# Seven of eight phases joined into two blocks, with the next phase's loads in the last round

**Profiler page.** One profiled execution on the slowest core, in us unless ns is written; L12 is line 12 of the kernel. 1 busy time (PEld: TensorE's weight loads), 2 busy tenths in 40 slices (PEclk: granted clock), 3 DMA queues, 4 the chain that ended last, 5 costly groups with the idle time before them and its releaser, 6 DMA issues. The chain is left out here.

```text
span 1741.0 us, 47602 instructions
## 1 busy us (share of the span) xinstructions
PE 1575.5 (90%) x17010; PEld 1262.4 (73%) x17010; DVE 1135.7 (65%) x2712; ACT 965.6 (55%) x1878; POOL 610.2 (35%) x613
## 2 busy tenths in 40 slices
PE   7979686996799999999999999999996996887998
PEld 5645564674478888888888888888885675665666
DVE  5656474563668778778777777787783774775444
ACT  4445353432477777777777777777773333443432
POOL 3431463112833434434434434334331432431000
PEclk9989898998799999999999999999998997998999
DMA  1120112002435545455454454454441001001100
GB/s 45 32 61 1 52 40 88 19 23 60 112 77 132 128 124 127 123 131 121 124 133 118 123 128 124 124 129 124 124 112 33 16 17 44 23 26 62 44 18 19
DMA packets 101948, 137.49 MB, mean 79 GB/s; under 512 B 27480, under 2 KB 71769, under 8 KB 101342
## 3 DMA queue, kind: packets, MB, share of 16 engines
q1 hardware_dynamic: 96374, 132.95, 30.1%
q10 hardware_dynamic: 5480, 3.27, 0.7%
HBM read 46.97 MB, written 10.49 MB: 33 GB/s over the span
## 5 line engine op out<-in xcount | busy, mean ns | idle before, releaser
L1994 DVE TENSOR_REDUCE xattn_part_max<-xattn_ring 128x1 f32<-128x400 f32 (+1 forms) x1024 | 518.0, 566 | 180.1 <-PE xattn_ring L2115 171.3
L1905 ACT ACTIVATE xattn_expo<-xattn_ps_b 128x512 f32<-128x512 f32 (+1 forms) x832 | 442.9, 603 | 105.2 <-PE xattn_ps_b L2138 101.7
L2138 PE MATMUL xattn_ps_b<-xattn_q_block,xattn_k_block 104*128 104x256 f32 (+1 forms) x1664 | 343.1, 300 | 2.2 <-DVE xattn_q_block L2006 1.5
L2115 PE MATMUL xattn_ring<-xattn_k_hi,xattn_q_bd_r 128*128 128x400 f32 (+1 forms) x1024 | 323.0, 376 | 7.6 <-DVE xattn_part_max L1994 6.6
L2138 PEld LDWEIGHTS xattn_ps_b<-xattn_q_block,xattn_k_block 104*128 104x128 f32 (+1 forms) x1664 | 279.5, 185 | 42.0 <-issue 18.2
L1812 POOL TENSOR_TENSOR xattn_k_lo<-xattn_k_full,xattn_k_hi 128x400 fp32r<-128x400 f32 (+1 forms) x128 | 133.7, 1045 | 473.4 <-ACT xattn_k_full L1877 468.7
L2153 PE MATMUL xattn_ps_o<-xattn_expo,xattn_v 128*32 128x128 f32 x6656 | 208.3, 274 | 0.0
L2115 PEld LDWEIGHTS xattn_ring<-xattn_k_hi,xattn_q_bd_r 128*128 128x128 f32 x1024 | 171.8, 190 | 30.3 <-issue 15.8
L2153 PEld LDWEIGHTS xattn_ps_o<-xattn_expo,xattn_v 128*32 128x32 f32 x6656 | 173.9, 110 | 26.4 <-issue 21.8
L2103 PE MATMUL xattn_ring<-xattn_w_kv,xattn_c 128*128 128x128 f32 (+1 forms) x832 | 115.2, 277 | 0.0
L2103 PEld LDWEIGHTS xattn_ring<-xattn_w_kv,xattn_c 128*128 128x128 f32 (+1 forms) x832 | 106.2, 190 | 11.4 <-issue 1.5
(11 more groups left out here) (432 smaller groups left out, 2592.3 us busy)
## 6 DMA issues: line engine op xcount, KB each, us to landing
xattn_k_block<-xattn_k_hi SPq DMA_DIRECT2D x256, 100.1 KB, 2.2
xattn_c<-ctxT SPq DMA_DIRECT2D x32, 800.5 KB, 4.2
xattn_k_block<-xattn_k_hi SPq DMA_DIRECT2D x256, 100.0 KB, 2.2
xattn_k_block<-xattn_k_lo SPq DMA_DIRECT2D x128, 100.1 KB, 2.2
xattn_k_block<-xattn_k_lo SPq DMA_DIRECT2D x128, 100.0 KB, 2.2
ffn0m_w<-moe_w SPq DMA_DIRECT2D x2, 1024.0 KB, 6.0
ffn1m_w<-moe_w SPq DMA_DIRECT2D x2, 1024.0 KB, 5.9
xattn_x<-x SPq DMA_DIRECT2D x16, 64.0 KB, 2.0
```

What stands on the lines that cost most here:

```text
L1905: nc.scalar.activation(expo[n % EXPOS][0:kn, half * 512:half * 512 + 512], ps_b[0:kn, h % SCORES], ACT.Exp).then_inc(exp_ready, 1)
L1994: nc.vector.tensor_reduce(part_max[:, j, c:c + 1], src[:, 0:CK[c][1]], AX.X, ALU.max).then_inc(first_max, 1)
L2115: nc.tensor.matmul(dst[:, 0:w], q_bd_r[par][:, j * Q:(j + 1) * Q], k_hi[:, a:a + w], start=True, stop=True).then_inc(first_in_psum, 1)
L2138: m = nc.tensor.matmul(ps_b[0:kn, h % SCORES, blk % 2 * BC:(blk % 2 + 1) * BC], k_block[par][:, blk, k0:k0 + kn], q_block[par][:, blk * BC ...
```

**Starting point.**

| What | Value |
|---|---|
| time, median of 3 runs | 1742.59 us (1742.42 to 1744.85) |
| time of the profiled execution | 1742.81 us |
| its span in the trace | 1741.0 us |
| TensorE busy | 1575.5 us (90%) |
| VectorE busy | 1135.7 us (65%) |
| ScalarE busy | 965.6 us (55%) |
| GpSimd busy | 610.2 us (35%) |
| mean granted TensorE clock | 0.954 |

**Reference program.**

```
x1 = cross_attention_0(x, first 64 rows of ctx)           # xattn0
x2 = state_space(x1)            # norm, projections, causal conv, scan, gate   ssm0
mid0, base0 = attention(x2)     # over the batches, position by position       ffn0a
x3 = experts(mid0, base0)       # 8 experts, the best 2                        ffn0m
x4 = cross_attention_1(x3, ctx of 1601 rows)              # xattn1
x5 = attention(x4)              # rotary positions, distance bias              attn1
mid1, base1 = latent_attention(x5)                        # ffn1a
out = experts(mid1, base1)      # 4 experts, the best 1                        ffn1m
```

**Change tried.** The four phases `xattn0`, `ssm0`, `ffn0a`, `ffn0m` share one block, and so do `attn1`, `ffn1a`, `ffn1m`; `xattn1` stays alone. Between the phases of a block there is no barrier and no clearing of semaphores. Each phase gets from the one before a `Handoff` with three functions: wait until n tiles of rows have been stored, issue and await the last stores, wait until PSUM is free. Neighbours take SBUF from opposite ends (`side`). The loads of weights and of the first rows are issued on the sync queue ahead of the last stores of the phase before; the attention by position (`ffn0a`) issues its first row loads after them. In the state-space phase `x_plus_h`, `gated`, `y` and `o` now lie in the buffers of `x_t`, `sig_c`, `xp` and `hn`. Semaphores that a phase doesn't use are no longer allocated.

```diff
+Handoff = namedtuple("Handoff", "rows_stored finish_stores psum_free")

 # attention_phase
-            return st.enter_context(nc.sbuf_tensor(f"{name}_{n}", shape, dt))
+            return st.enter_context(nc.sbuf_tensor(f"{name}_{n}", shape, dt, side=side))
...
+        def rows_stored(sp, n):
+            for s in per:
+                sp.wait_ge(stored[s], 16 * len(outs) * (n // SLOTS))
+
+        def finish_stores(sp):
+            store(sp, ROUNDS - 1, 0)
+            store(sp, ROUNDS - 1, 1)
+            rows_stored(sp, TILES)
+
+        def psum_free(pe):
+            pe.wait_ge(out_ready, TILES)
+
+        @block.sync
+        def _(sp):
+            if before:
+                for dst, src in loads:
+                    sp.dma_start(dst[:], src).then_inc(weights_loaded, 16)
+                if by_position:
+                    before.finish_stores(sp)
+                else:
+                    before.rows_stored(sp, SLOTS)
+                load(sp, 0, 0)
+                load(sp, 0, 1)
+                if not by_position:
+                    before.finish_stores(sp)
+            in_order({"load": lambda i, g: None if before and i == 0 else load(sp, i, g),
+                      "out": lambda i, g: None if i == ROUNDS - 1 else store(sp, i, g)})
...
 # TensorE, start of the attention, expert and state-space phases
             pe.wait_ge(weights_loaded, 16 * len(loads))
+            before.psum_free(pe)
...
 # moe_phase
+            before.rows_stored(sp, TC)
             sp.dma_start(xa[:], xv[0]).then_inc(x_loaded, 16)
+            sp.dma_start(base[:], bv[0]).then_inc(base_loaded, 16)
             for dst, src in loads:
                 sp.dma_start(dst[:], src).then_inc(weights_loaded, 16)
             sp.dma_start(w1_s[:], dr[w1]).then_inc(w1_loaded, 16)
             sp.dma_start(w2_s[:], dr[w2]).then_inc(w2_loaded, 16)
-            sp.dma_start(base[:], bv[0]).then_inc(base_loaded, 16)
+            before.finish_stores(sp)
...
 # state_space_phase
-        x_plus_h = sb("x_plus_h", [P, TILES, P])
-        gated = sb("gated", [P, 2, CH, W])
-        y = sb("y", [P, 2, CH, W])
-        o = sb("o", [P, CH, W])
+        x_plus_h = x_t
+        gated = sig_c
+        y = xp
+        o = hn[:].rearrange("p (c t) d -> p c (t d)", c=CH)
...
-                for c in range(CH):
+            for dst, src in loads:
+                sp.dma_start(dst, src).then_inc(weights_loaded, 16)
+            for c in range(CH - 1):
+                before.rows_stored(sp, (c + 1) * TC)
                 sp.dma_start(x_t[:, c * TC:(c + 1) * TC], xv[c]).then_inc(x_loaded[c], 16)
             for dst, src in late_loads:
                 sp.dma_start(dst, src).then_inc(late_weights_loaded, 16)
-                for c in range(CH):
-                    sp.wait_ge(out_ready, c + 1)
-                    sp.dma_start(ov[c], o[:, c].rearrange("p (t d) -> p t d", d=P)).then_inc(stored, 16)
-                sp.wait_ge(stored, 16 * CH)
+            before.finish_stores(sp)
+            sp.dma_start(x_t[:, (CH - 1) * TC:], xv[CH - 1]).then_inc(x_loaded[CH - 1], 16)
...
 # build
+    sems = []
+    with nc.Block() as block:
+        done = attention_phase(nc, block, sems, "left", None, dr, "xattn0", ...)
+        done = state_space_phase(nc, block, sems, "right", done, dr, "ssm0", x_in=x1, out=x2)
+        done = attention_phase(nc, block, sems, "left", done, dr, "ffn0a", ...)
+        moe_phase(nc, block, sems, "right", done, dr, "ffn0m", ...)
+    end_phase(nc, sems)
     cross_attention_phase(nc, dr, "xattn1", x_in=x3, out=x4)
+    sems = []
+    with nc.Block() as block:
+        done = attention_phase(nc, block, sems, "left", None, dr, "attn1", ...)
+        done = attention_phase(nc, block, sems, "right", done, dr, "ffn1a", ...)
+        moe_phase(nc, block, sems, "left", done, dr, "ffn1m", ...)
+    end_phase(nc, sems)
```

More of the change, by code:

```diff
@@ L259, in in_order @@
                     stages[stage](i, g)
[L261 to L285, removed]
-                for s in per:
[L287 to L297, removed]
-                if latent:
[L299 to L324, removed]
-                    n = i * GROUPS + g + 1
[L326 to L362, removed]
-            @block.scalar
-            def _(act):
@@ new lines, in load @@
+        def load(sp, i, g):
+            for s in slots_of(g):
+                if i:
+                    sp.wait_ge(kept, count(i - 1, s))
+                    if ctx is not None:
+                        sp.wait_ge(v_in_psum, count(i - 1, s))
+                for q in range(PIECES):
+                    sp.dma_start(x_t[s][q * B:(q + 1) * B] if by_position else x_t[s][:],
+                                 xv[i * SLOTS + s, q] if by_position else xv[i * SLOTS + s]).then_inc(x_loaded[s], 16)
+                if ctx is not None:
+                    sp.dma_start(c_t[s][:].rearrange("p (b k) -> p b k", b=NB),
+                                 ctx[:, bass.ds(i * (SLOTS * NB) + s * NB, NB), 0:L]).then_inc(x_loaded[s], 16)
@@ new lines, in store @@
+        def store(sp, i, g):
+            for s in slots_of(g):
+                sp.wait_ge(out_ready, count(i, s))
+                for o, buf in zip(ov, (y_a, y_b) if keep_norm else (y_a,)):
+                    sp.dma_start(o[i * SLOTS + s], buf[s][:]).then_inc(stored[s], 16)
+        def rows_stored(sp, n):
[5 more added lines that the diff above has]
+            rows_stored(sp, TILES)
@@ new lines, in _ @@
+            act.wait_ge(weights_loaded, 16 * len(loads))
+            nc.scalar.activation(ident_r[:], ident[:], ACT.Copy).then_inc(idents_ready, 1)
+            if not alibi:
+                nc.scalar.activation(ident_b[:], ident[:], ACT.Copy).then_inc(idents_ready, 1)
+            if v_bias:
+                nc.scalar.activation(bv_wide[:], ident[:], ACT.Identity, scale=0.0, bias=col(v_bias)).then_inc(bv_spread, 1)
+            if q_bias:
+                nc.scalar.activation(bq_scaled[:], col(q_bias), ACT.Copy, scale=SCALE).then_inc(bq_ready, 1)
+                act.wait_ge(bq_ready, 1)
@@ new lines, in keep, with copy_qk @@
+            def keep(i, g):
+                for s in slots_of(g):
+                    if i:
+                        act.wait_ge(out_ready, count(i - 1, s))
+                    act.wait_ge(h_ready, count(i, s))
+                    if keep_norm:
+                        nc.scalar.activation(h_kept[s][:], h[s][:], ACT.Copy)
+                    nc.scalar.activation(x_kept[s][:], x_t[s][:], ACT.Copy).then_inc(kept, 1)
+            def copy_qk(i, g):
+                if not rope:
+                    for s in slots_of(g):
+                        act.wait_ge(qk_in_psum, count(i, s))
+                        nc.scalar.activation(kT[s][:], ps[s][:, 0, P:2 * P], ACT.Identity,
+                                             bias=col(k_bias) if k_bias else 0.0).then_inc(k_ready, 1)
+                        nc.scalar.activation(qT[s][:], ps[s][:, 0, 0:P], ACT.Identity, scale=SCALE,
+                                             bias=bq_scaled[:] if q_bias else 0.0).then_inc(q_ready, 1)
@@ new lines, in copy_latent, with exponential @@
+            def copy_latent(i, g):
+                if latent:
+                    for s in slots_of(g):
+                        act.wait_ge(latT_in_psum, count(i, s))
+                        nc.scalar.activation(latT[s][:], repeated(ps[s][:, 1, P:2 * P], latT[s]), ACT.Identity,
+                                             scale=col("L1_ffn_ln_g"), bias=col("L1_ffn_ln_b")).then_inc(latT_ready, 1)
+            def exponential(i, s):
+                act.wait_ge(shifted, count(i, s))
+                nc.scalar.activation(probs[s][:].rearrange("p (r h) k -> p r (h k)", r=2), ps[s][:, :, 0:RC],
+                                     ACT.Exp).then_inc(probs_ready, 1)
@@ new lines, in copy_probs, with copy_att @@
+            def copy_probs(i, g):
+                for s in slots_of(g):
+                    act.wait_ge(probsT_in_psum, count(i, s))
+                    nc.scalar.activation(probsT[s][:].rearrange("p g n -> p (g n)"),
+                                         ps[s][:].rearrange("p a n -> p (a n)")[:, 0:NG * P], ACT.Copy).then_inc(probsT_ready, 1)
+            def copy_att(i, g):
+                for s in slots_of(g):
+                    act.wait_ge(attT_in_psum, count(i, s))
+                    nc.scalar.activation(attT[s][:], ps[s][:, 0, 2 * P:3 * P], ACT.Copy).then_inc(attT_ready, 1)
@@ new lines, in finish @@
+            def finish(i, g):
+                for s in slots_of(g):
+                    dve.wait_ge(out_in_psum, count(i, s))
+                    dve.wait_ge(kept, count(i, s))
+                    if i:
+                        dve.wait_ge(stored[s], i * (16 * len(outs)))
+                    if keep_norm:
+                        nc.vector.tensor_tensor(y_a[s][:], ps[s][:, 0, 0:P], h_kept[s][:], ALU.add).then_inc(out_a_ready, 1)
+                        dve.wait_ge(out_a_ready, count(i, s))
```

(222 more changed lines are left out.)

1462 lines of the change are left out of this document (647 added, 815 removed).

**After the run.** Run time went down by 1.6%.

The kernel after the change takes 1715.86 us (median of 4, 1710.49 to 1717.79) against 1743.72 us before (median of 4); the ratio is 0.9835 with a 95% interval of 0.9810 to 0.9859. A second set of executions of the same kernel gave 1711.90 us (median of 4, 1711.27 to 1713.02) against 1743.09 us, a ratio of 0.9818 (0.9802 to 0.9835). All eight together have a median of 1712.50 us.

What follows compares the result with a forecast made beforehand. No engine but a chain bounds handovers: stores land, engines meet, loads issue and land, VectorE statistics, then TensorE. 22.2 (state-space, two expert phases) + 7.0 (latent attention) + 1.3 (attention by position) = 30.5 us, giving 1712 us, between 1703 and 1720.

Steps and rivals of the forecast that it cites:

- The sum: Five handovers: 22.2 (state-space and two expert phases) + 7.0 (latent attention) + 1.3 (attention by position) = 30.5 us.
- The latent attention: Handover there: VectorE idled 4.69 us, TensorE waited longer for the mask; both start at about 1461.6, gaining 7.0 us.
- What was on the chain: At handovers: stores land, engines meet, loads are issued and land, VectorE takes statistics, TensorE starts; meeting removed at five.
- Rows and weights: State-space and expert phase starts: with both already in SBUF, statistics follow VectorE's last eviction directly, about 22.2 us.
- Landing: Attention by position: row loads still follow all stores, so landing stays and only the meeting goes, 1.3 us.
- The queue: Last round of the old phase: weights' loads move to the sync queue, whose long idle stretches make them cost nothing.
- the rival of held-up stores: Sync queue: early loads delay last stores, some 7 us at each of five handovers, about 1747 us; slower: chance 0.02.
- Shared buffers: State-space phase: sharing buffers adds no wait that the prediction could see.
- The clock: At handovers: TensorE, idle 3 to 4 us instead of 11, may restart at a better clock; a little more gain.

**Why the prediction was right.**

Main cause: at four handovers between phases VectorE had been idle, 26.9 us in all (6.48, 7.70, 4.69 and 8.02), while the old phase's stores landed, the engines met, and the next phase's rows and weights were issued and landed. With the first rows and the weights loaded during the last round of the old phase, and no meeting, these waits are gone. The five phases behind a joined handover became 30.9 us faster in the traces; over eight executions the median is 1712.50 us against 1743.09 before.

- **The sum.** It forecast 30.5 us at five handovers: 6.48 for the state-space phase, 7.70 and 8.02 for the expert phases, 7.0 for the latent attention and 1.3 for the attention by position. The trace shows 5.85, 7.85, 9.06, 7.32 and 0.82 (a second trace 5.80, 7.56, 8.52, 7.22 and 1.07). The mechanism held at each place. That the total came within half a microsecond is in part luck, for the misses, from 0.6 us below the forecast to 1.0 us above it, cancel.
- **The latent attention.** Its 7.0 us let TensorE start together with the first normalised tile; TensorE starts 0.50 us after it, so the working should have given 6.5. What made up for this is that the first rows of all four tiles were in, so VectorE came from its first statistics to that tile in 2.45 us and not in 3.39.
- **What was on the chain.** It named a chain of stores landing, engines meeting, loads issued and loads landed, and priced only the meeting by itself, at 1.3 us. With the blocks joined but every load back behind the last stores the kernel took 1738.01 us, so joining alone is worth about 5 us, 1.2 to 1.7 us of VectorE's wait at each of the four places. With the loads early as well, but every engine waiting for the old stores to land, it took 1724.53 us, 13.5 us less. Without that wait it took 1711.90 us, another 12.6, of which 9.6 can be placed at the four handovers. So the loads weigh some 13 us and the landing some 10 to 13, and the landing comes off the path only when neither a load nor an engine waits for it.
- **Rows and weights.** It treated the load for which VectorE waits as one thing. With the weights early and the rows late the kernel took 1733.83 us, only 4.2 us better than with both late: at the expert phases the rows land 0.9 to 1.5 us ahead of the constants, and end the wait themselves once the constants are early.
- **Landing.** It kept the landing of the stores at the attention by position and took off only the meeting, 1.3 us, a figure that no row gave. The gap from the last store's issue to the first row load fell from 3.18 to 2.10 us, 1.1 us. At the state-space phase that gap is 1.28 us (108.30 to 109.58). The Trainium skill (DMA: Bandwidth & Descriptors, section "Anatomy of one DMA — SWDGE (gpsimd) path") gives about 2.0 us of fixed time for a transfer, mostly the receipt after the last byte. The page speaks of another kind of queue; here the last store's issue of 0.32 us and the 1.28 us after it make 1.6 us, of the same order.
- **The queue.** It held that weights on the sync queue cost nothing. At the first expert phase the loads run from 261.68 to 265.92 us, and the next store follows at 268.50, when its row tile is ready. At the other four handovers the issue of the loads put ahead of the stores ended at least 4 us before the next store, so the rival of held-up stores did not come about.
- **Shared buffers.** It saw no wait from sharing buffers in the state-space phase. With the same sharing but the first rows late, that phase took 66.03 us from VectorE's first statistics to its last store, against 66.00 before: none shows.
- **The clock.** Its hope of a better restart was not borne out. TensorE's idle time fell from 11.53 to 3.76 us at the first expert phase and from 10.71 to 3.20 at the latent attention, yet the granted clock fell all the same to the lower level (0.50, that is 1.2 GHz): at the first expert phase it was 1.00 up to 275.5 us and 0.50 from 276.0, before the first transposes at 276.42, which took 1.16 us as against 1.15 before. How long the low level lasted moved both ways. At the last expert phase the first 32 large matmuls took 15.39 us as against 16.36, which is the 1 us more that this phase gave; at the state-space phase the first eight took 5.91 us as against 4.08, which goes with the 0.6 us less there.
- **The first measurement.** The first set's median of 1715.86 us was 4 us above the forecast, the second set's 1711.90 on it. In the profiled execution of the first set 3.1 us were lost in the second cross-attention, whose code is the same, in a stretch with a wait of 1.71 us for one transfer and a granted clock of 0.83 over 10 us; a second trace of the same kernel has neither. The other executions of that set were not traced. The sum also left out 1.1 us at the ends of the two joined blocks, which both traces have.

**What to carry to other kernels.**

At a handover between phases, look at the first instruction of the engine that starts the new phase and at what ended its wait: if that is a load, follow the chain back through the landing of the stores before counting the barrier. Here taking out the barrier was worth some 5 us of 31 and early weights on top of it another 4; the rest came only when the rows (9 us more) and then the engines' own start (13 us more) were freed from the last stores too, since whichever stays behind takes the place of the others. A part that needs rows from everything before it, like the attention by position here, keeps the landing of stores and loads (5.62 us of idle VectorE) when the blocks are joined.

**What was not expected of the hardware.**

**A shorter pause didn't keep TensorE at the higher clock.** Windows of the first 15 us of the state-space phase, before and after, counted from VectorE's first statistics (us, then busy us of TensorE, its weight loads, VectorE, ScalarE and GpSimd, granted clock, DMA share, GB/s):

```profile
114.92:120.00 5.08, 0.66 (x3) 0.66 (x4) 4.98 (x32) 0.00 (x0) 2.15 (x3) 0.50 0.99 311
120.00:125.00 5.00, 4.99 (x17) 3.21 (x17) 4.84 (x21) 2.84 (x5) 3.68 (x5) 0.69 0.04 14
125.00:130.00 5.00, 5.00 (x19) 2.71 (x18) 4.79 (x9) 3.86 (x8) 3.42 (x4) 1.00 0.00 0
```

```profile
107.88:112.96 5.08, 2.04 (x8) 1.26 (x8) 4.98 (x34) 1.16 (x2) 2.16 (x3) 0.57 0.45 122
112.96:117.96 5.00, 4.87 (x9) 2.50 (x10) 4.83 (x21) 1.55 (x3) 3.67 (x5) 0.50 0.18 45
117.96:122.96 5.00, 5.00 (x18) 2.60 (x17) 4.79 (x9) 3.55 (x7) 3.41 (x4) 0.92 0.00 0
```

After the change TensorE's pause is 0.48 us, and it works a little from 108.11 on, in pieces. Its clock is still 1.00 up to 108.5, then falls to 0.50 (1.2 GHz), and stays there throughout the second window, where before it had risen within it (0.69). The first eight projections fall into that stretch; their lines in the timelines, before and after:

```profile
122.29 4.08 PE L1403 MATMUL ssm_pj<-ssm_hT,ssm_w_in 128*128 128x512 f32 x8
```

```profile
114.13 5.91 PE L1450 MATMUL ssm_pj<-ssm_hT,ssm_w_in 128*128 128x512 f32 x8
```

They take 1.8 us longer. The phase is 0.7 us longer (from VectorE's first statistics to the last store's issue 66.0 us before and 66.7 after); that these 0.7 us are what is left of the 1.8 fits, but isn't shown: with the first rows late the same eight took 5.23 us and that stretch 66.03. At the last expert phase it went the other way: in the window from 8.9 to 13.9 us after the first statistics the granted clock was 0.69 before and 0.88 after (0.78 in the second trace), and the first 32 matmuls of 128x512 took 16.36 us before and 15.39 after (15.93).

**The end of a joined block takes longer.** The sync queue before and after at the end of the first block:

```profile
410.99 12.32 SPq L832 DMA_DIRECT2D x_after<-ffn0m_y  x16
425.43 0.41 SPq L1698 DMA_DIRECT2D xattn_x_res<-x_after  x1
```

```profile
395.98 12.33 SPq L868 DMA_DIRECT2D x_after<-ffn0m_y  x16
411.28 0.41 SPq L1746 DMA_DIRECT2D xattn_x_res<-x_after  x1
```

From the end of the last store's issue to the next phase's first load it was 2.12 us and is 2.97 us, and 2.96 us in the second trace; at the second block's end the span closes 2.87 us after it, where it was 2.64. The semaphores of four and of three phases are cleared there instead of one phase's, which would fit, but nothing here shows that they are the cause.
